# Cross attention on one core: interleaving a head pair's score columns by key, packing the first loads, and ending the last two tiles on VectorE

**Profile.** The page is one execution under the profiler, slowest core; times in us unless marked ns, Lnnn a source line. Parts: engine busy times, 40 slices in busy tenths (PEclk is TensorE's granted clock), DMA queues, the critical chain, the costliest instruction groups (busy, mean ns, idle before and its releaser), DMA issues.

```text
span 397.9 us, 8212 instructions
## 1 busy us (share of the span) xinstructions
PE 384.1 (97%) x2688; PEld 354.8 (89%) x2688; DVE 296.4 (74%) x648; ACT 311.9 (78%) x1367; POOL 288.6 (73%) x284
## 2 busy tenths in 40 slices
PE   8999999999999999999999999999999999999993
PEld 6686979999999989999999889999999889999983
DVE  6573778788687777876887687868887777787874
ACT  2465666999988748999898558998979569989982
POOL 8285169579965896689865896688955895789864
PEclk9999999999999999999999999999999999999998
DMA  6981981116460170228440170137440330322001
GB/s 208 398 283 69 337 276 74 63 67 142 111 217 34 30 283 15 65 65 202 135 153 15 53 263 14 68 108 172 129 156 2 89 119 20 122 77 79 27 15 41
DMA packets 29580, 47.71 MB, mean 120 GB/s; under 512 B 10465, under 2 KB 22626, under 8 KB 29538
## 3 DMA queue, kind: packets, MB, share of 16 engines
q1 hardware_dynamic: 28816, 46.45, 36.2%
q10 hardware_dynamic: 722, 0.74, 0.5%
HBM read 40.44 MB, written 6.74 MB: 119 GB/s over the span
## 4 chain that ended last, share of the span: by engine, by line
PE 75%; DVE 8%; ACT 7%; POOL 3%; DMA 3%; SPq 2%; issue 1%; POOLq 0%; DVEq 0%; ACTq 0%
PE bank L352 21%; PE bank L353 21%; PE bank L354 20%; PE bank L516 8%; DMA fs<-in_wv 3%; ACT attn L722 2%; PE bank L428 1%; ACT fs L753 1%; PE bank L462 1%; PE bank L380 1%; POOL xrow L1220 1%; POOL fs L1206 1%; PE bank L416 1%; SPq L307 1%; ACT kh_all L694 1%
## 5 line engine op out<-in xcount | busy, mean ns | idle before, releaser
L753 ACT ACTIVATE fs<-fs,negmax 128x77 f32<-128x77 f32 x496 | 172.4, 354 | 17.0 <-DVE negmax L990 12.5
L1206 POOL TENSOR_TENSOR fs<-fs,rsum 128x616 f32<-128x616 f32 x62 | 75.6, 1219 | 52.8 <-DVE rsum L1001 52.8
L753 ACT ACTIVATION_READ_ACCUMULATOR fs<-fs,negmax 128x1 f32 x496 | 95.7, 193 | 0.0
L1200 POOL TENSOR_TENSOR fs<-fs,rb 128x1232 f32<-128x1232 f32 x32 | 90.9, 2848 | 0.0
L352 PE MATMUL bank<-vo_hi,pt_hi 128*128 128x256 f32 x310 | 89.6, 289 | 0.0
L353 PE MATMUL bank<-vo_lo,pt_hi 128*128 128x256 f32 x310 | 86.7, 280 | 0.0
L354 PE MATMUL bank<-vo_hi,pt_lo 128*128 128x256 f32 x310 | 86.6, 280 | 0.0
L985 DVE SCALAR_TENSOR_TENSOR fs<-fs,bank 128x462 f32<-128x462 f32 (+1 forms) x96 | 55.4, 578 | 30.7 <-PE bank L354 28.5
L352 PE MATMUL bank<-g_hi,x1T_hi 128*128 128x462 f32 (+1 forms) x192 | 71.8, 374 | 0.0
L353 PE MATMUL bank<-g_lo,x1T_hi 128*128 128x462 f32 (+1 forms) x192 | 67.1, 349 | 0.0
L354 PE MATMUL bank<-g_hi,x1T_lo 128*128 128x462 f32 (+1 forms) x192 | 66.9, 348 | 0.0
(11 more groups left out here) (169 smaller groups left out, 761.5 us busy)
## 6 DMA issues: line engine op xcount, KB each, us to landing
fs<-in_fside SPq DMA_DIRECT2D x32, 616.0 KB, 4.0
xT_sb<-in_xT SPq DMA_DIRECT2D x4, 1024.0 KB, 6.7
out<-work SPq DMA_DIRECT2D x32, 128.0 KB, 1.8
rb<-rb_rows SPq DMA_DIRECT2D x4, 616.0 KB, 5.6
xrow<-in_x SPq DMA_DIRECT2D x4, 512.0 KB, 5.2
xrow<-in_x SPq DMA_DIRECT2D x4, 384.0 KB, 3.2
blk_v_hi<-vh_parts SPq DMA_DIRECT2D x8, 154.0 KB, 4.6
blk_v_lo<-vh_parts SPq DMA_DIRECT2D x8, 154.0 KB, 4.9
```

The costliest lines, as they stand in the source:

```text
L753: ins = nc.scalar.activation(e, e, ACT.Exp, bias=negmax[:, s % 2, h:h + 1], accum_out=sums[:, s % 2, h:h + 1])
L1200: g_.tensor_tensor(f_slot(s), f_slot(s), rb1[:, :], ALU.add).then_inc(f_biased, 1)
L1206: g_.tensor_tensor(p, p, rsum[:, s % 2, h0:h1].unsqueeze(2).broadcast_to([P, h1 - h0, KEYS]), ALU.mult).then_inc(probs_ready, 1)
```

**Timings so far.**

- time, median of 3 runs: 398.83 us (398.74 to 401.08)
- the profiled execution: 399.74 us, span 397.9 us, granted TensorE clock 0.997
- TensorE busy: 384.1 us, 97% of the span, 2688 matmuls
- ScalarE busy: 311.9 us, 78%
- VectorE busy: 296.4 us, 74%
- GpSimd busy: 288.6 us, 73%
- DMA: 47.71 MB, mean 120 GB/s
- first energy product of batch 0 starts: 40.52 us
- one tile of the last batch's loop (first transpose to first transpose): 341.39 to 349.34 us, 7.95 us

**Computes.**

```python
# layer 0: gated cross attention, x1 is (4, 1024, 256), x2 the context (4, 77, 256)
q, k, v = x1 @ Wq.T + bq, x2 @ Wk.T + bk, x2 @ Wv.T + bv
out = softmax(q @ k.T) @ v
s = out @ W1.T + b1 + out @ W2.T + b2 + out @ W3.T + b3
x = gamma * (out * sigmoid(s)) + x1
# layer 1: 16 heads of 64, 77 keys, fside is (4, 16, 1024, 77) and is added twice
qh, kh, vh = heads(x @ wq + bq), heads(ctx @ wk + bk), heads(ctx @ wv + bv)
weights = softmax(qh @ kh.T / sqrt(64) + fside + fside)
out = concat(weights @ vh) @ wo + bo + x
y = (out - mean) * rsqrt(var + 1e-6) * ln_g + ln_b
```

**Patch.** The columns of a tile are put in another order. Heads are taken in groups of four, as two lots of two whose columns alternate key by key; the host lays fside out in this order, and every access of one head now steps over two elements. In this order a chunk of 128 columns with step 2 belongs to one head pair alone, and what is left of the pairs (26 keys of one head of each) fills two more chunks of 104 columns. The fold then takes one product for each of the eight whole chunks and two for each of the two chunks of remainders: 12 products, 36 matmuls. The remainders' values and output weights are gathered in the setup (`left_hi`, `left_lo`, `wol_hi`, `wol_lo`), and a batch's values come in 18 loads, 4 before. The split of the score matrices is done in 8 fills of 308 columns, 6 before, and written with step 2. `f_bias` reads the bias row with its two heads 77 elements apart. In the setup the weights are packed by the host and come in fewer loads, the transposed x is loaded later, layer 0's value matrix is split straight from PSUM, and the bias row is formed in four strips of 32 output partitions. In the end VectorE does the last affine step of tiles 6 and 7; before, it did that of tile 7 alone and GpSimd that of tile 6.

```diff
...
+GP = 4
+GW = 2 * PW
+CUT = P - KEYS
+LEFT = KEYS - CUT
+LEFT_ROWS = 4 * LEFT
+CH = PAIRS + HEADS // 8
+LEFT_STRIDE = 4 * LEFT
+LEFT_WIDTH = (GP - 1) * LEFT_STRIDE + 2 * LEFT
+VWIDTH = LEFT_WIDTH + PAIRS * P
+PAD_ROW = 96
+STRIP = 32
+STRIPS = P // STRIP
+STRIP_PAIRS = PAIRS // STRIPS
+STRIP_HEADS = HEADS // STRIPS
...
+END_FILLS = [(0, 2, None), (2, 4, 8), (4, 6, None), (6, 8, 9)]
...
+        def f_head(s, h):
+            at = (s % SLOTS) * HK + h // 2 * PW + h % 2
+            return fs[:, at:at + PW - 1:2]
+
+        def f_heads(s, h0, h1):
+            return f_slot(s, h0 * KEYS, h1 * KEYS).rearrange("p (g k l) -> p g k l", k=KEYS, l=2)
+
+        def f_chunk(s, c):
+            if c < PAIRS:
+                g, lane = c // 2, c % 2
+                at = (s % SLOTS) * HK + g * GW + g % 2 * 2 * LEFT + lane
+                return fs[:, at:at + 2 * P - 1:2]
+            at = (c - PAIRS) * 2 * GW + 2 * P
+            return f_slot(s, at, at + LEFT_ROWS)
+
+        def left_head(pr):
+
+            return (0, 0) if pr // 2 % 2 else (1, CUT)
...
+                    sp.dma_start(blk[:, 0:GP * LEFT_STRIDE].bitcast(F32).rearrange("p (g n) -> p g n", g=GP)[:, :, 0:2 * LEFT],
+                                 left_dram[part, :, bass.ds(b * GP * 2 * LEFT, GP * 2 * LEFT)].rearrange("p (g n) -> p g n", g=GP)).then_inc(v_loaded, 16)
                     for h in range(2):
                         rows = slice(h * DK, (h + 1) * DK)
-                        dst = blk[rows, :].bitcast(F32).rearrange("p (r n) -> p r n", r=PAIRS)[:, :, h * KEYS:(h + 1) * KEYS]
-                        src = v_dram[part, rows, :].rearrange("p (r n) -> p r n", r=PAIRS)[:, :, bass.ds(b * KEYS, KEYS)]
-                        sp.dma_start(dst, src).then_inc(v_loaded, 16)
+                        dst = blk[rows, LEFT_WIDTH:VWIDTH].bitcast(F32).rearrange("p (u w l n) -> p u w l n", u=2, w=2, l=2)
+                        src = v_dram[part, rows, :].rearrange("p (u w l n) -> p u w l n", u=2, w=2, l=2)
+                        for w in range(2):
+                            left, k0 = left_head(2 * w)
+                            n = CUT if left == h else KEYS
+                            key = LEFT if left == h and k0 == 0 else 0
+                            at = P - n if h else 0
+                            for u in range(2):
+                                sp.dma_start(dst[:, u, w, :, at:at + n], src[:, u, w, :, bass.ds(b * KEYS + key, n)]).then_inc(v_loaded, 16)
...
-            sp.dma_start(cT_sb, cT.rearrange("(c p) n -> p c n", p=P)).then_inc(ld_ctx, 16)
-            sp.dma_start(wk0_sb, wk0T.rearrange("(c p) n -> p c n", p=P)).then_inc(ld_wk0, 16)
-            sp.dma_start(wv0_sb, wv0T.rearrange("(c p) n -> p c n", p=P)).then_inc(ld_wv0, 16)
-            sp.dma_start(wq0_sb, wq0.rearrange("(c p) n -> p c n", p=P)).then_inc(ld_wq0, 16)
-            for i, w in enumerate((w1T, w2T, w3T)):
-                sp.dma_start(w123[:, i, :].rearrange("p (c n) -> p c n", c=DC), w.rearrange("(c p) n -> p c n", p=P)).then_inc(ld_w123, 16)
+            sp.dma_start(rb1[:, 0:DC * AK + DC * D], ctx_wk0).then_inc(ld_ctx_wk0, 16)
+            sp.dma_start(work[:, DC * D:3 * DC * D], wqv0).then_inc(ld_wqv0, 16)
+            sp.dma_start(xrow[:, 0:3 * DC * D], w123).then_inc(ld_w123, 16)
             sp.dma_start(wk_sb, wk.rearrange("(c p) n -> p c n", p=P)).then_inc(ld_wk, 16)
             sp.dma_start(wv_sb, wv.rearrange("(c p) n -> p c n", p=P)).then_inc(ld_wv, 16)
-            load_xT(0)
-            sp.dma_start(wqT_sb[:, :, :], wqT.rearrange("(c p) n -> p c n", p=P)).then_inc(ld_w1, 16)
+            sp.dma_start(wqT_sb[:, :, :].rearrange("p c n -> p (c n)"), wqT).then_inc(ld_w1, 16)
+            sp.dma_start(ln_gb[:, :, :], rows[R_LNG:R_LNB + 1, :].partition_broadcast(P)).then_inc(ld_ln, 16)
             sp.wait_ge(w_lo_ready, 2)
             for c in range(DC):
-                sp.dma_start(wo_raw[:, c, :].rearrange("p (k n) -> p k n", n=D),
-                             wo[c * (HEADS * DK // DC):(c + 1) * (HEADS * DK // DC), :].rearrange("(k p) n -> p k n", p=P)).then_inc(ld_wo, 16)
+                sp.dma_start(wo_raw[:, c, :], wo[:, c * HEADS * DK:(c + 1) * HEADS * DK]).then_inc(ld_wo, 16)
+            sp.wait_ge(*evacuated(FILL_OF["vvs", NB - 1]))
+            load_xT(0)
...
-            sp.dma_start(rb_dram.rearrange("b (h n) -> h b n", h=HEADS), rb_all.rearrange("h (b n) -> h b n", b=NB)).then_inc(rb_stored, 16)
+            for g in range(STRIPS):
+                sp.dma_start(rb_dram.rearrange("b (h n) -> h b n", h=HEADS)[g * STRIP_HEADS:(g + 1) * STRIP_HEADS, :, :],
+                             rb_all[g * STRIP:g * STRIP + STRIP_HEADS, :].rearrange("h (b n) -> h b n", b=NB)).then_inc(rb_stored, 16)
...
+            sp.wait_ge(left_ready, PAIRS)
+            for part, buf in enumerate((work, rb1)):
+                sp.dma_start(left_dram[part, :, :], buf[:, 0:NB * GP * 2 * LEFT]).then_inc(v_stored, 16)
...
+            for wol, whole in ((wol_hi, wo_hi), (wol_lo, wo_lo)):
+                for lane in range(2):
+                    for w in range(2):
+                        e, _ = left_head(2 * w)
+                        sp.dma_start(wol[lane * DK:(lane + 1) * DK, w:GP:2, :].bitcast(F32),
+                                     whole[e * DK:(e + 1) * DK, 2 * w + lane:PAIRS:GP, :].bitcast(F32)).then_inc(wol_loaded, 16)
...
-                        for pr in range(PAIRS):
-                            ins = mm(dst[0:HEADS, 0:AK], bq_blk[:, pr * HEADS:(pr + 1) * HEADS], kh_all[:, pr, :], start=pr == 0, stop=pr == PAIRS - 1)
+                        for i in range(STRIP_PAIRS):
+                            for g in range(STRIPS):
+                                pr = g * STRIP_PAIRS + i
+                                ins = mm(dst[g * STRIP:(g + 1) * STRIP, 0:AK], bq_blk[:, pr * STRIP:(pr + 1) * STRIP], kh_all[:, pr, :],
+                                         start=i == 0, stop=i == STRIP_PAIRS - 1)
...
-                    pairs = [pr for pr in range(PAIRS) if pr * PW < (c + 1) * P and (pr + 1) * PW > c * P]
-                    for pr in pairs:
-                        at = pr * VSTRIDE + c * P - pr * PW
-                        ins = three_pass(dst, blk_v_hi[:, at:at + P], blk_v_lo[:, at:at + P], wo_hi[:, pr, :], wo_lo[:, pr, :],
-                                         pr == pairs[0], pr == pairs[-1])
+                    if c < PAIRS:
+                        at = slice(LEFT_WIDTH + c * P, LEFT_WIDTH + (c + 1) * P)
+                        ins = three_pass(dst, blk_v_hi[:, at], blk_v_lo[:, at], wo_hi[:, c, :], wo_lo[:, c, :], True, True)
+                    else:
+                        for i in range(2):
+                            g = 2 * (c - PAIRS) + i
+                            at = slice(g * LEFT_STRIDE - i * 2 * LEFT, g * LEFT_STRIDE - i * 2 * LEFT + LEFT_ROWS)
+                            ins = three_pass(dst[0:LEFT_ROWS, :], blk_v_hi[:, at], blk_v_lo[:, at], wol_hi[:, g, :], wol_lo[:, g, :], i == 0, i == 1)
...
+                    dst = T_BANK[PT_BANK[k]][:, (c - c0) * P:(c - c0 + 1) * P]
+                    ins = nc.tensor.transpose(dst if c < PAIRS else dst[0:LEFT_ROWS, :], f_chunk(s, c), ident[:, :])
...
+                        nc.scalar.activation(left_hi[lane * DK:(lane + 1) * DK, :, n // 2, :, lane],
+                                             src[rows, :].rearrange("p (b n) -> p b n", b=NB)[:, :, k0:k0 + LEFT], ACT.Identity,
+                                             bias=cols_sb[rows, C_BV1 + n:C_BV1 + n + 1]).then_inc(vh_hi_ready, 1)
...
-                c, k = n // 3, n % 3
-                a, e = SCORE_COLS[k]
-                act.wait_ge(g_filled, b * 6 + n + 1)
-                copy(g_hi[:, c, a:e], S_BANK[k][:, 0:e - a]).then_inc(g_hi_ready, 1)
+                c, g = n // GP, n % GP
+                act.wait_ge(g_filled, b * G_FILLS + n + 1)
+                copy(g_hi[:, c, g * GW:(g + 1) * GW].rearrange("p (m l) -> p l m", l=2),
+                     S_BANK[n % 3][:, 0:GW].rearrange("p (l m) -> p l m", l=2)).then_inc(g_hi_ready, 1)
...
-                    e = f_slot(s, h * KEYS, (h + 1) * KEYS)
+                    e = f_head(s, h)
                     ins = nc.scalar.activation(e, e, ACT.Exp, bias=negmax[:, s % 2, h:h + 1], accum_out=sums[:, s % 2, h:h + 1])
...
-                        if n >= 2:
-                            dve.wait_ge(vvs_lo_ready, n - 1)
-                        v.tensor_scalar(vvs_raw[n % 2][:, 0:D], ps[i % 8][0:KEYS, 0:D], small[0:KEYS, 0:1], None, ALU.mult).then_inc(vvs_chain, 1)
-                        v.tensor_tensor(vvs_raw[n % 2][:, D:2 * D], ps[i % 8][0:KEYS, D:2 * D], bias_rows[0:KEYS, 0, :],
-                                        ALU.add).then_inc(su_dve, 1)
+                        gate = ps[i % 8][0:KEYS, D:2 * D]
+                        v.tensor_tensor(gate, gate, bias_rows[:, 0, :], ALU.add).then_inc(vvs_biased, 1)
...
```

(127 more changed lines are left out.)

219 lines of the change are left out of this document (117 added, 102 removed).

**Outcome.** Change in run time: +4.8%.

The changed kernel takes 418.99 us (median of 4 runs, 418.65 to 420.14) against 399.78 us for the kernel before in the same comparison: ratio 1.0481, 95% interval 1.0453 to 1.0508. It is slower by 4.8%, where 388 us was forecast.

A forecast was written before the change was run, and what follows sets the result against it. The prediction took TensorE to bound the kernel from the end of the setup to the last tile. Fold -7.2, setup -3, end -1.5 and score fills +1 summed to -10.7 us: 388 us, range 381 to 399.

The forecast's parts named there:

- 2 given back: Setup: each tile of values takes more small steps and 18 loads, costing 2 us against 5 gained, 3 us net.
- TensorE is never idle in the fold: Fold: TensorE, busy 97% of the span, never idles there, so a matmul removed is time removed.
- 5 us gained in the setup: Setup: fewer issues and strips shorten waits of 11.95 us for a weight load and 4.31 us for the bias row's products.
- two more score fills in each head: Heads: two more score fills in each, on engines with slack there, cost perhaps 1 us in all.
- taken as free: Accesses with step 2, among them ScalarE's exponentials: expected to cost nothing.
- the bias add as costing little: GpSimd's bias add, reading the row with a step of 77 elements: expected to add little.
- The rival that the prediction priced: GpSimd's bias add half again as slow: tile 9 us, 16 to 20 us added, 405 us; slower given 0.17.
- The slower side: Whole kernel: the outcome that the change makes it slower, chance 0.17, with GpSimd named as the strongest way there.
- the 7.2 us forecast: Fold: 17 products become 12 in a batch; 5 products 0.36 us apart in 4 batches give back 7.2 us.
- The 1.5 us forecast at the end: End: one tile's two affine steps, 0.74 + 0.75 us, leave GpSimd's last chain, saving 1.5 us.

**Why the prediction was wrong.**

**The main cause: 18 value loads in place of 4.** It is the largest of four costs in the 19.2 us. The prediction named the 18 loads and put them among "2 given back" in the setup, and held that TensorE is never idle in the fold. That term was mis-sized, and in the first batch TensorE was idle in the fold: what counted was the time to issue the loads, not their bytes. One queue issued a load every 0.65 us, so the values of the first batch were ready at 67.9 us; TensorE had to wait 7.6 us for them and then ran at half clock (granted clock 0.50) until about 73 us, some 2.5 us more by an estimate from its products, which started every 0.39 us in place of 0.21. With the values in 6 loads of whole blocks and all else kept, which leaves out the zeros that the fold needs, the changed kernel took 410.58 us instead of 418.99. The kernel before, given 16 loads for the same bytes, went from 400.47 to 408.15 us. So both ways the issues are worth about 8 us. Most of it lies in the first batch; the batches 1 and 2 of the changed kernel lost 1.3 and 1.6 us, in its trace to a tile of fside that came late behind the issues, and those of the kernel before with 16 loads only 0.4 and 0.2 us. With 6 loads TensorE still waited 2.7 us, because the queue began them 4.2 us later than before: it first stored the gathered remainders and waited for them to land. The Trainium skill, page "DMA: Bandwidth & Descriptors", section "Rules for kernel authors", advises to coalesce many small transfers; the two runs agree in direction, by about 8 us.

**The setup's lead was won and given back.** The forecast of 5 us gained in the setup by packed loads and strips was sound: the weight load that ends the first wait was in use at 14.8 us instead of 19.3 us, and the bias row's products took 2.28 us instead of 4.31. But a subtraction over one row of 256 elements on VectorE lay beside GpSimd's subtraction of 4.54 us and took 4.53 us, where it took 0.40 us clear of that, and TensorE waited 6.0 us for the copy of the query bias behind it. The setup ended 1.3 us later than before. With the subtraction moved behind GpSimd's and the copy moved to an earlier place, the first energy product started at 33.8 us instead of 41.6 (40.4 in the kernel before) and the kernel took 413.93 us, 5.1 us less. The Trainium skill, page "GPSIMD Engine Reference", section "Key points", says that GpSimd shares its SBUF interfaces with VectorE and contends with instructions of two SBUF inputs; the trace agrees: the blocked operation reads two, and ended 0.28 us after GpSimd's.

**Eight fills were not cheap.** The prediction gave two more score fills in each head 1 us in all, "on engines that have slack". An engine's slack over the span says nothing of a chain: three banks hold the fills, and TensorE waited for a bank to be split and free, 0.5 us in the first head and 1.0 us in each of the others. With six contiguous fills, whose columns no longer match the rest, the changed kernel took 414.26 us, 4.7 us less; the number of fills and their step were not changed one by one.

**Step 2 costs a little.** It was taken as free, and the bias add as costing little. With step 2 the weight load of a transpose takes 205 ns, read contiguously 140; the bias add takes 3269 ns, read contiguously 2852. With both read contiguously, so that the columns no longer match, the kernel took 417.72 us, 1.3 us less and within the spread of the runs; in the profiled execution each of the batches 1 to 3 is 1.1 to 1.3 us shorter. The rival that the prediction priced, a bias add half again as slow and a kernel of 405 us, is not what happened: the add became 15% slower, GpSimd's 7.5 us of a tile's 7.95 had nearly room for it, and with the add at its old length TensorE waited as long for GpSimd's division as with step 2 (4.9 and 4.7 us in all). The slower side, given a chance of 0.17, came true by another way than the one named.

**What held.** Five products less in a batch's fold gave 1.5 us in batch 3; if the other batches gained as much, that is 6 us in all against the 7.2 us forecast. TensorE was the bound there. This gain stood against the four costs above. The 1.5 us forecast at the end, from one tile's last steps moved off GpSimd, did not show: from the first transposes of the last tile but one to the end of the span the profile has 19.2 us, 18.7 before. Two small fills of memory that GpSimd now does ahead of that tile's second division, 0.31 and 0.32 us in the chain, stand on the way; their part was not tested alone.

**What stays open.** With all four costs taken away the kernel took 394.86 us, 24.1 us less than the changed kernel and some 5 us less than the kernel before (399.81 us beside it). Its columns no longer match, so this is a measure of the costs and not a time that the change reaches as it stands. Even so its first batch takes 84.9 us against 78.5 in the kernel before; of that, 3.7 us are the wait for the values, and the rest was not traced.

**What to carry to other kernels.**

When a change splits a transfer, multiply the number of issues by the issue time of the queue (0.65 us here) and compare the end with the moment the first consumer wants the data. Here the first batch had nothing to hide the issues under, while the batches 1 and 2 lost only 1.3 and 1.6 us to them. A long wait of TensorE can cost more than its length: after the 7.6 us the granted clock was 0.50 when the work returned. And look at what runs on GpSimd beside a small VectorE operation on the path: a subtraction of 0.40 us with two inputs in SBUF took 4.53 us beside GpSimd's 4.54 us.

**What the runs showed of the hardware that was not expected.**

A VectorE subtraction of 1 x 256 elements took 4.53 us beside a GpSimd subtraction of 128 x 2048 that took 4.54 us, and 0.40 us clear of it; with the two pieces moved, four VectorE operations that read one input from PSUM ran at 0.54 us each while the same GpSimd subtraction went on (28.20 to 32.82 us). Weight loads from columns 8 bytes apart took 205 ns on average against 140 ns from contiguous ones, and four transposes 0.47 us against 0.44. In the changed kernel's setup two VectorE additions of 77 x 256 elements with both inputs in SBUF took 2.08 and 2.46 us, beside GpSimd's subtractions from 13.34 us on; in the kernel before, the two of 128 x 256 ended before GpSimd's subtractions began and took 0.41 and 0.42 us.
